# A graph network on one core: clearing, parameter loads, early gathers and waits moved between the second normalisation, the initial step and the first step

## The edit

- `LK0` goes from 120 to 140 and `SO0` from 126 to 112, and the slot calculation goes from chunk 16 to chunk 18 of the first normalisation. Its small tiles use memory of the convolution's ranks.
- The parameters of the gated network and the sorted edges are loaded by SyncE at chunk 24 of the second normalisation. SyncE, in place of GpSimd, waits for the scatters at its end.
- In the initial step GpSimd clears `agg` in 49 pieces of 512 columns and one at the end of the tile, one before each of its 49 gathers; the edges' ranks are computed behind the first rows.
- The first four groups of gathers of the first step (16 transfers) are issued by GpSimd at the end of the initial step.

```diff
-LK0 = 120
-SO0 = 126
+LK0 = 140
+SO0 = 112
...
         def apply0(...):
...
-                    if i == NCH // 3:
+                    if i == 18:
                         slots()
...
         def apply1(...):
             def sync(sp):
...
+                    if i == NCH // 2:
+                        for ins in (sp.dma_start(wih[:], W_ih), sp.dma_start(whh[:], W_hh), sp.dma_start(wmsg[:], W_msg),
+                                    sp.dma_start(bmsg[:], b_msg.partition_broadcast(P)),
+                                    sp.dma_start(bih[:], b_ih.rearrange("(g p) -> p g", p=P),
+                                                 allow_slow_non_contiguous=True),
+                                    sp.dma_start(bhh[:], b_hh.rearrange("(g p) -> p g", p=P),
+                                                 allow_slow_non_contiguous=True)):
+                            ins.then_inc(s_gru, 16)
+                        first_in(sp)
+                        sp.dma_start(sorted_[:], sort_tab.rearrange("(p j) w -> p j w", j=EC)).then_inc(s_edges, 16)
...
+                sp.wait_ge(s_gru, 16 * 6)
+                sp.wait_ge(s_edges, 16)
+                for q in range(RR):
+                    sp.wait_ge(s_out[q], 16 * RT * ((NCH - 1 - q) // RR + 1))
             def gpsimd(pool):
...
-                first_in(pool)
-                for q in range(RR):
-                    pool.wait_ge(s_out[q], 16 * RT * ((NCH - 1 - q) // RR + 1))
...
+        GR = 4
+        G = [sb(f"G{i}", [P, TQ, D], F32, ctx) for i in range(GR)]
+        s_g = [sem(f"gathered{i}") for i in range(GR)]
+
+        def first_gathers(pool, g):
+            for q in range(TQ):
+                pool.indirect_dma_start(G[g % GR][:, q, :], None, first_tab,
+                                        bass.IndirectOffsetOnAxis(ap=sorted_[:, TQ * g + q, 0:1], axis=0)
+                                        ).then_inc(s_g[g % GR], 16)
...
             @block.sync
             def _(sp):
-                loads = [sp.dma_start(sorted_[:], sort_tab.rearrange("(p j) w -> p j w", j=EC)),
-                         sp.dma_start(wih[:], W_ih), sp.dma_start(whh[:], W_hh), sp.dma_start(wmsg[:], W_msg),
-                         sp.dma_start(bmsg[:], b_msg.partition_broadcast(P))]
-                for t, v in ((bih, b_ih), (bhh, b_hh)):
-                    loads.append(sp.dma_start(t[:], v.rearrange("(g p) -> p g", p=P), allow_slow_non_contiguous=True))
-                for ins in loads:
-                    ins.then_inc(s_w, 16)
...
             @block.gpsimd
             def _(pool):
-                nc.gpsimd.memset(agg[:], 0.0).then_inc(s_pl, 1)
-                pool.wait_ge(s_w, 16 * 7)
+                nc.gpsimd.memset(agg[:, EPAD:EPAD + CW], 0.0).then_inc(s_pl, 1)
                 for i in range(HALF):
+                    nc.gpsimd.memset(agg[:, CW * i:CW * (i + 1)], 0.0).then_inc(s_pl, 1)
                     pool.indirect_dma_start(found[:, i, :], None, node_tab,
...
                 pool.wait_ge(s_found, 16 * HALF)
+                for g in range(GR):
+                    first_gathers(pool, g)
...
             @block.vector
...
                 for i in range(HALF + 3):
                     if i < HALF:
                         rows(i)
+                    if i == 0:
+                        edge_ranks()
...
             @block.tensor
...
                     if i < HALF:
                         transposes(i)
+                    if i == 0:
+                        edge_ranks()
...
```

More of the change, by code:

```diff
@@ L125, in build @@
         iota_w = sb("iota_w", [P, HI], F32, ctx)
+        W_msg, b_msg, W_ih, W_hh, b_ih, b_hh = gru
+        wih = sb("wih", [P, 3 * D], F32, ctx)
+        whh = sb("whh", [P, 3 * D], F32, ctx)
+        wmsg = sb("wmsg", [P, D], F32, ctx)
+        bmsg = sb("bmsg", [P, D], F32, ctx)
+        bih = sb("bih", [P, 3], F32, ctx)
+        bhh = sb("bhh", [P, 3], F32, ctx)
+        sorted_ = sb("sorted", [P, EC, 2], I32, ctx)
         identb = sb("identb", [P, P], BF16)
@@ L567, in _ @@
                 act.wait_ge(s_hout[1], 16 * (NCH // 2))
-        node_look = sb("node_look", [P, HI, 2], I32)
-        pay0 = sb("pay0", [P, EC, 2], I32)
         def ranks(c, psL, psH):
@@ L577, in ranks @@
             s_read = stage_sem("rk_read")
+            node_look = sb("node_look", [P, HI, 2], I32, c)
+            pay0 = sb("pay0", [P, EC, 2], I32, c)
             has = sb("has", [P, HI], F32, c)
@@ L639, in sync @@
                 sp.dma_start(node_tab.rearrange("(p j) w -> p j w", j=HI), node_look[:]).then_inc(s_out3, 16)
-            return vector, tensor, sync, s_read, s_out3
+            return vector, tensor, sync, s_read, s_out3, (row_p, row_t)
         def columns_done(eng, s_done, count):
@@ L955, in build, with apply0 @@
         bn_t = [sb(f"bn_t{i}", [P, D]) for i in range(2)]
-        def apply0(c, banks, spare, first_in):
+        def apply0(c, banks, spare, small, first_in):
             s_hin = [stage_sem(f"ap_h{i}") for i in range(AR)]
@@ L974, in apply0 @@
             pf = sb("pf", [P, EC], F32, c)
[L975 to L978, removed]
+            pi4, pj4 = (t[:, 0:EC] for t in small)
+            pg, ph = (t[:, EC:2 * EC].bitcast(F32) for t in small)
             hv, ov, wv = (t.rearrange("(c p t) f -> c p t f", p=P, t=RT) for t in (h_tab[0], o_tab[0], h_tab[1]))
@@ L1028, in slots @@
                     do(nc.vector.tensor_tensor(pf[:], pf[:], occ[:], ALU.add))
[L1029 to L1037, removed]
+                    do(nc.vector.tensor_copy(pi4, pf[:]))
+                    do(nc.vector.tensor_scalar(pj4, pi4, P - 1, None, ALU.bitwise_and))
+                    do(nc.vector.tensor_copy(pg, pj4))
+                    do(nc.vector.tensor_scalar(pj4, pi4, 7, None, ALU.logical_shift_right))
+                    do(nc.vector.tensor_copy(ph, pj4))
+                    do(nc.vector.scalar_tensor_tensor(pf[:], pg, float(EC), ph, ALU.mult, ALU.add))
+                    do(nc.vector.tensor_copy(pg, edge_src[:, 0:EC]))
+                    do(nc.vector.tensor_scalar(pg, pg, float(NPAD), None, ALU.is_ge))
+                    do(nc.vector.scalar_tensor_tensor(sort_at[:], pg, float(FAR), pf[:], ALU.mult, ALU.add))
                     do(nc.vector.tensor_copy(pair[:, :, 0], dst_at[:]))
@@ L1071, in apply1 @@
             s_mst = [stage_sem(f"a1_mst{i}") for i in range(4)]
+            s_gru, s_edges = stage_sem("a1_gru"), stage_sem("a1_sorted")
             xb = [t[:, 0:RT, :] for t in spare[0:AR]]
@@ L1269, in build @@
             banks = psum_pairs(c, "l0_ps")
-            rk_vector, rk_tensor, rk_sync, rk_read, rk_out = ranks(c, banks[1], banks[2])
+            rk_vector, rk_tensor, rk_sync, rk_read, rk_out, rk_free = ranks(c, banks[1], banks[2])
             cv_vector, cv_tensor, cv_scalar, cv_gpsimd, cv_sync, cv_filled, cv_scattered, cv_free, _ = convolve(
@@ L1274, in build @@
                                                                                    0, LK0, False)
-            ap_vector, ap_scalar, ap_gpsimd, ap_sync = apply0(c, banks, cv_free[0:AR], st_in)
+            ap_vector, ap_scalar, ap_gpsimd, ap_sync = apply0(c, banks, cv_free[0:AR], rk_free, st_in)
             block = c.enter_context(nc.Block())
@@ L1351, in build @@
         early.close()
[L1352 to L1359, removed]
         brz = sb("brz", [P, 2], F32, ctx)
         agg = sb("agg", [P, EPAD + CW], F32, ctx)
-        sorted_ = sb("sorted", [P, EC, 2], I32, ctx)
         base = sb("base", [1, EC], I32, ctx)
@@ L1374, in build @@
         msgv = [t.rearrange("(c p t) f -> c p (t f)", p=P, t=TPC) for t in msg_tab]
-        s_w = stage_sem("i_w")
         s_xin = [stage_sem(f"i_x{i}") for i in range(XR)]
@@ L1497, in next_messages @@
                                             ALU.add).then_inc(s_me1, 1)
[L1499 to L1508, removed]
                 def rows(i):
@@ L1517, in rows, with edge_ranks @@
                                                 ALU.mult, ALU.add).then_inc(s_norm, 1)
+                def edge_ranks():
+                    do(nc.vector.tensor_tensor(brz[:], bih[:, 0:2], bhh[:, 0:2], ALU.add))
+                    do(nc.vector.tensor_copy(rankf[:], sorted_[:, :, 1]))
+                    do(nc.vector.tensor_scalar(rankf[:], rankf[:], float(-EPAD), None, ALU.add))
+                    do(nc.vector.tensor_copy(base[:], rankf[0:1, :]))
+                    dve.sem_inc(s_srt, 1)
+                    dve.wait_ge(s_srt, 2)
+                    do(nc.vector.tensor_tensor(lrank[:], psM1[:].rearrange("p t f -> p (t f)")[:, 0:EC], rankf[:],
+                                               ALU.subtract))
+                    dve.sem_inc(s_srt, 1)
                 for i in range(HALF + 3):
@@ L1573, in _, with edge_ranks @@
             def _(pe):
[L1574 to L1577, removed]
+                def edge_ranks():
+                    pe.wait_ge(s_srt, 1)
```

(18 more changed lines are left out.)

## What the kernel has to compute

```python
h = jnp.maximum(_layernorm(x, axis=-1), 0.0)
x = x + _L0_gnn_ref(h, edge_index, ...)      # two layers: sort_conv, batch_norm, x = x + h
h = jnp.maximum(_layernorm(x, axis=-1), 0.0)
x = x + _L1_gnn_ref(h, edge_index, ...)      # five steps:

messages = h[col] @ W_msg.T + b_msg
agg = jax.ops.segment_sum(messages, row, num_segments=num_nodes)
gi = agg @ W_ih.T + b_ih
gh = h @ W_hh.T + b_hh
...
h_new = (1.0 - z) * n + z * h
```

## Where the time went without the edit

| what | before |
|---|---|
| time, median of 3 (lowest to highest) | 5510.9 us (5510.51 to 5520.32) |
| the profiled execution: its time, its span | 5494.14 us, 5492.4 us |
| busy share of TensorE, VectorE, ScalarE, GpSimd | 75%, 70%, 50%, 62% |
| first normalisation: first multiplication by the scale, last store issued | 1021.8 us, 1279.42 us |
| last scatter into `sort_tab` issued in the first normalisation | 1279.85 us |
| second normalisation: first increment of the node number, last scatter issued | 1977.6 us, 2498.01 us |
| initial step: last store issued | 2811.24 us |
| first step: first and last start of its 196 gathers | 2815.1 us, 3058.6 us |

### One profiled run, no edit

One profiled execution on the slowest core, in us unless ns is written; L12 is line 12 of the kernel. 1 busy time (PEld: TensorE's weight loads), 2 busy tenths in 40 slices (PEclk: granted clock), 3 DMA queues, 4 the chain that ended last, 5 costly groups with the idle time before them and its releaser, 6 DMA issues. The chain is left out here.

```text
span 5492.4 us, 61509 instructions
## 1 busy us (share of the span) xinstructions
PE 4100.3 (75%) x15022; PEld 2295.8 (42%) x15022; DVE 3824.5 (70%) x7518; ACT 2752.6 (50%) x5325; POOL 3390.6 (62%) x3399
## 2 busy tenths in 40 slices
PE   8965448303444965546889999999999998995697
PEld 5632223101222433433556555655565544553343
DVE  8986663798665378875768777877787678762276
ACT  6852222212222246656878546854685477444433
POOL 8967777777777647774247754710570067677677
PEclk9976769756666988878999999999999999997798
DMA  6743337884111898865868646854675478874455
GB/s 212 267 160 100 99 103 265 290 284 135 46 46 45 282 270 259 262 208 165 241 217 262 206 144 198 258 195 138 215 253 182 136 235 253 258 224 145 141 179 162
DMA packets 628093, 1062.87 MB, mean 194 GB/s; under 512 B 105048, under 2 KB 258158, under 8 KB 627740
## 3 DMA queue, kind: packets, MB, share of 16 engines
q1 hardware_dynamic: 498972, 818.46, 45.8%
q0 software_dynamic: 100544, 163.41, 10.9%
q10 hardware_dynamic: 28224, 77.08, 3.6%
HBM read 599.34 MB, written 464.81 MB: 194 GB/s over the span
## 5 line engine op out<-in xcount | busy, mean ns | idle before, releaser
L1866 POOL DMA_INDIRECT r_G<-msg_tab,srow x784 | 740.1, 944 | 913.1 <-issue 810.3
L860 PE MATMUL l_ps<-cv_V,cv_cwi 128*128 128x448 f32 x896 | 474.1, 696 | 773.5 <-DVEq L847 773.5
L860 PEld LDWEIGHTS l_ps<-cv_V,cv_cwi 128*128 128x128 f32 x896 | 217.9, 251 | 1030.2 <-issue 540.6
L1254 POOL DMA_INDIRECT x_tab<-a_r,node_pos x392 | 379.8, 969 | 222.4 <-issue 116.2
L2127 DVE TENSOR_TENSOR agg<-r_psS,agg 128x128 f32 x980 | 281.1, 287 | 284.6 <-PE r_psS L1973 211.4
L729 POOL DMA_INDIRECT o_tab<-cv_ob,put_idx x392 | 387.8, 989 | 122.7 <-issue 118.2
L1947 PE MATMUL r_psR<-r_hin,whh 128*128 128x512 f32 x882 | 454.1, 597 | 0.9 <-ACT r_ohn L2046 0.9
L721 POOL DMA_INDIRECT cv_M<-h_tab,gat_src x392 | 373.8, 954 | 119.5 <-issue 119.5
L1898 PEld LDWEIGHTS r_psM<-wmsg,r_hnew 128*128 128x128 f32 x2744 | 361.6, 192 | 170.0 <-issue 140.7
L1973 PE MATMUL r_psS<-r_sel,r_G 128*128 128x128 f32 x1960 | 301.7, 302 | 126.5 <-DMA r_G<-msg_tab,srow 125.0
L1898 PE MATMUL r_psM<-wmsg,r_hnew 128*128 128x128 f32 x2744 | 364.2, 276 | 3.9 <-DVE r_hnew L2191 3.9
(11 more groups left out here) (293 smaller groups left out, 10786.6 us busy)
## 6 DMA issues: line engine op xcount, KB each, us to landing
r_hin<-ht_tab SPq DMA_DIRECT2D x441, 256.0 KB
msg_tab<-r_m SPq DMA_DIRECT2D x392, 256.0 KB
ht_tab<-r_hnew SPq DMA_DIRECT2D x343, 256.0 KB
o_tab<-o_blank SPq DMA_DIRECT2D x98, 512.0 KB, 4.7
st_h<-h_tab SPq DMA_DIRECT2D x98, 512.0 KB, 3.8
st_o<-o_tab SPq DMA_DIRECT2D x98, 512.0 KB, 4.7
r_oin<-ht_tab SPq DMA_DIRECT2D x161, 256.0 KB
i_x<-x_tab SPq DMA_DIRECT2D x49, 528.0 KB
```

The source lines that it names most:

```text
L860: ins = nc.tensor.matmul(psO[:, h, 0:HW], cwi[m][:], V[i % 2][m][:, HW * h:HW * (h + 1)], start=m == 0, stop=m == 3)
L1254: pool.indirect_dma_start(x2_tab, bass.IndirectOffsetOnAxis(ap=node_pos[:, j:j + 1], axis=0), rb[i % RR][:, t, :], None).then_inc(s_out[i ...
L1866: pool.indirect_dma_start(G[g % GR][:, q, :], None, msg_tab[s % 3] if s else first_tab, bass.IndirectOffsetOnAxis(ap=at, axis=0)).then_inc ...
```

## Timing with the edit

The kernel now needs 0.55% less time.

| | before | after |
|---|---|---|
| time, median (lowest to highest) | 5510.7 us (5508.14 to 5520.32), 4 runs | 5476.88 us (5472.06 to 5485.31), 4 runs |
| ratio to before, 95% interval | | 0.9945 (0.993 to 0.9959) |
| the profiled execution: time, span | 5494.14 us, 5492.4 us | 5479.31 us, 5477.5 us |

The change is faster by 33.8 us by the medians, by 30 us by the ratio (5510.7 x 0.0055), with an interval of 23 to 39 us. The two profiled spans differ by only 14.9 us: the execution of before that was profiled was 16.6 us under its median.

A forecast was written before the change was run, and what follows sets the result against it. VectorE was taken to bound the first normalisation, the DMA (near 0.80) the initial step, TensorE the first step. The terms 10 + 17 + 3 - 1 = 29 us led from 5510.9 to 5482 us, range 5473 to 5495.

The forecast's parts named there:

- this stage's start: Start of the initial step: rows can start when the first load lands, 20 us earlier, of which 17 us were counted.
- the gap between the stages: Gap of 11.58 us between the stages: may shrink by some 3 us if SyncE's wait ends sooner than GpSimd's; a guess.
- three reasons for the earlier rows: Initial step: clearing in 49 pieces, ranks behind the first rows and parameters already there let rows start 20 us earlier.
- The 3 us deducted for the loop: Initial step: 17 counted of 20 us, for running near 0.80 of the DMA, less loaded ahead, and pieces holding up VectorE.
- the wait for the gathers: First normalisation: VectorE's 10.04 us wait before the slot calculation's first cast should be gone at chunk 18, about 10 us off.
- The 14 scatters fewer: First normalisation: they keep GpSimd from ending last and go to the second statistics, where it has time; no size given.
- The loads in the second normalisation: Second normalisation: the loads put into it may cost 1 us.
- The early gathers: First step: the 16 gathers issued early bring nothing, since TensorE is busy 238.20 of 245 us.
- The way to slower: Pieces holding VectorE throughout return the 20 us, loads hold up two chunks, about 20 us: near 5520 us; slower 0.02.

## Looking back

### Why the prediction was right

The forecast was 5482 us (5473 to 5495); measured were 5476.88 us. The forecast gain of 29 us is one of 34 us by the medians and 30 us by the ratio. Its terms, against several traces:

- **The main cause of the gain is that the sums are no longer cleared in one piece at the start of the initial step.** The forecast took this stage's start as 20 us too long and counted 17. With the clearing cut into pieces, and nothing else changed, the kernel took 5483.4 us against 5508.5 us, ratio 0.9954 (0.9937 to 0.997); with every other part of that start changed and the clearing in one piece it took 5504.8 us, ratio 0.9998 (0.9987 to 1.0008). The clearing takes 21.43 us of GpSimd, and a cast or a multiplication of rows by VectorE that met it lasted until it was over: the cast 15.24 us in the kernel before (0.47 us where only a piece ran beside it), four operations on rows 17.51 us where these stood first (1.36 us after the change). From the last scatter to the first store of states the traces show 42.3 us before and 22.3 us after; without the 2 us of the gap between the stages this is 18 us, where 17 were counted. With the whole of this start changed and nothing else it is 23.7 us. With one clearing at the end of the stage in place of the pieces this stretch was as short (20.7 us), but the clearing then held up the next stage, and the kernel took 16 us more than the change.
- **The loads and the later ranks are worth less than the forecast made of them.** It named three reasons for the earlier rows side by side: the pieces, the ranks behind the first rows, and the parameters already there. With the pieces alone the traces show 28.7 us from last scatter to first store, 13.6 us less than before; with the loads and the later ranks as well 23.7 us, 5.0 us less again; with the loads and the later ranks, but the clearing in one piece, 39.3 us, 3.0 us less than before. The times don't show these 3 to 5 us: the ratio was 0.9954 with the pieces alone, 0.996 (0.9946 to 0.9974) with all three, and 0.9998 with the clearing in one piece.
- **The 3 us deducted for the loop were not lost there.** The forecast expected the loop to run with less loaded ahead and a piece to hold VectorE up now and then. The loop from first to last store took 274.4, 261.2 and 265.2 us in three traces with pieces (mean 266.9) and 265.4, 269.7, 273.5, 270.8 and 271.4 us in five without (mean 270.2). It varies by 13 us from trace to trace, and those with pieces are no longer than the others. A piece holds VectorE up for very little: the longest of the loop's operations on rows took 816 ns after the change and 534 ns before. The 9 us by which the one pair of traces before and after differ there lie within that spread.
- **The first normalisation gave 11 us, where 10 were counted, but not as told.** The text said that the wait for the gathers would be gone at chunk 18. It is not: it was 6.8, 2.5 and 10.4 us in three traces (mean 6.6), and at chunk 16 it was 10.0, 21.1, 17.7, 17.7 and 14.0 us in five (mean 16.1). The trace that the forecast was read from had the shortest of these. The difference of the means is 9.5 us, about what VectorE takes for two chunks (2 x 4.99 us), and that step of the forecast held. That two chunks would end the wait failed: 6.6 us of it stayed. That the number came out all the same is luck, since the one wait that was read, 10.04 us, happened to be as long as two chunks. With the stage's end the stretch fell from a mean of 274.8 us (268.5, 279.8, 276.4, 276.2, 273.2) to 263.5 us (263.7, 259.5, 267.4). The change without its part in the initial step took 5494.9 us against 5510.0 us, ratio 0.9972 (0.996 to 0.9983), 15 us, which holds these 11 us and the 2 us of the gap below; no run takes the later calculation, the gathers and the scatters one by one.
- **Of the two numbers that move gathers and scatters, only one did anything.** `LK0`, raised from 120 to 140, moved no gather: GpSimd issues both groups back to back, and by 1018 us it had issued 121 after the change and 124 before. The 14 scatters fewer did keep GpSimd from ending last, as the forecast said: its last one was issued 11 us ahead of the last store, and before it was 0.4 us behind it. By an estimate from the distance of two scatters, 1.29 us, 14 more would have ended 18 us later, near 1283 us and 7 us behind the last store. Where they went they cost nothing: from this stage's end to the second normalisation's first scale it is 681.9 us after and 683.2 us before.
- **The gap between the stages gave 2 us, where a guess said 3.** GpSimd was idle 11.1 to 11.6 us across the barrier in five traces with its own wait for the scatters (11.58, 11.59, 11.11, 11.58 and 11.45 us) and 9.61 us in each of three with SyncE's wait. With the whole start as before and SyncE waiting, last scatter to first store was 40.3 us in place of 42.3 us.
- **The loads in the second normalisation cost nothing, where 1 us was counted**: the second normalisation, from its scale to its last scatter, took 526.4 to 526.9 us in four traces with them and 526.5 to 526.9 us in four without.
- **The early gathers brought nothing, as said**: from first load to first matmul of the sums the first step took 258.3, 260.1 and 257.7 us with them, 259.3, 258.8, 257.8, 261.0 and 260.0 us without. TensorE is busy for 97% of it before and 96% after.

The way to slower, each of 49 pieces holding VectorE for its whole length and the loads holding up two chunks, did not come: the loop is no longer with pieces (means 266.9 and 270.2 us), nor is the second normalisation with the loads.

By the traces, 11.3 us of the first normalisation and 20.0 us of the start (42.3 - 22.3, the 2 us of the gap among them) make 31 us, between the 30 us of the ratio and the 34 us of the medians. The two parts measured alone, the start of the initial step (22 us, 14 to 30) and all the rest (15 us, 9 to 22), add up to 37 us, more than the 30 us of the whole but within its interval of 23 to 39 us. What stays open is how much the pieces alone are worth: 25 us by the times (16 to 35), 13.6 us by their trace. The traced execution was the slowest of four, which took 5475.2 to 5498.8 us, and four can't settle it.

The Trainium skill, on its page "SBUF — State Buffer", section "Who interferes with whom", says that VectorE's copy, cast and tensor_scalar can contend with GpSimd for a pair of ports that the two share, and that the loser is blocked for the other's whole instruction. These traces agree: 17.51 us beside the clearing, 1.36 us beside a piece; the ports themselves no row shows. The same section of the Trainium skill says that a VectorE instruction with two inputs in SBUF contends with a GpSimd instruction that reads SBUF, and not with one that only writes it. The traces agree with that as well: in the kernel before, an addition of two tensors took 0.16 us in the midst of the clearing, just ahead of the cast that was held:

```profile
2516.67 0.16 DVE L1500 TENSOR_TENSOR brz<-bih,bhh 128x2 f32<-128x2 f32 x1 [35.18 <-DMA bhh<-in_L_gnn_b_hh_dram]
```

### What to carry to other kernels

Before a long fill on GpSimd is called free because it runs beside other engines, look at VectorE's rows in its time: here one cast of 15 us was such a fill seen from the other side, and with the fill in pieces of half a microsecond it took 0.5 to 1.2 us. Moving the fill to the stage's end, where nothing ran beside it, gave back 16 us. And where a wait rests on gathers issued one by one, read it from several executions: here it was 10 to 21 us for the same kernel.

### What was not expected of the hardware

- GpSimd's issue of a gather, 0.94 us as a rule, took up to 2.0 us in the statistics, and 29 to 38 of the 196 took over 1.2 us, depending on the execution. In all eight traces GpSimd also stood 2.7 to 5.6 us before the 114th gather; what it waited for there no run shows. Together these made the time from the first to the last issue 268.9 us in the first trace of the kernel before and 280.4 us in the second, and VectorE's wait grew with it.
- The last gather took longer to VectorE's cast where loads kept coming: 6.2 and 5.2 us in the two traces where the DMA engines were busy 0.77 and 0.98 of that time, 2.3 to 2.6 us in the six where VectorE had stood for 10 us and more and they were busy 0.04 to 0.06 of it.
